# Reordering the first steps of a layer pipeline: early chunks ahead of later projections

**Profiler page.** How to read it: one execution, slowest core, us unless ns; L and a number is a source line. 1 busy time by engine, 2 the same in 40 slices (tenths; PEclk the granted TensorE clock), 3 DMA queues, 4 the chain that set the end, 5 groups by cost and what they waited for, 6 DMA issues and landing times. The chain is left out here.

```text
span 216.1 us, 3921 instructions; the slowest of 8 cores (212.3 to 216.1 us)
## 1 busy us (share of the span) xinstructions
PE 196.7 (91%) x1166; PEld 145.4 (67%) x1166; DVE 163.8 (76%) x451; ACT 143.6 (66%) x430; POOL 122.1 (57%) x153
## 2 busy tenths in 40 slices
PE   7498899996999989999999879999999899999990
PEld 6155677885789979899979646677886455454450
DVE  1279668999999999998899954748993444498925
ACT  3259698897989989899986558555998622221200
POOL 7183233599985999687773754624899211130402
PEclk9669799999999999999999979985999999999999
DMA  5998853200240004200000000000000018996011
GB/s 137 278 321 259 286 216 87 62 0 2 53 98 3 2 0 99 51 0 3 0 2 3 2 0 2 0 0 2 3 0 0 0 28 208 217 215 126 11 38 50
DMA packets 8883, 15.45 MB, mean 71 GB/s; under 512 B 1722, under 2 KB 5662, under 8 KB 8222
## 3 DMA queue, kind: packets, MB, share of 16 engines
q1 hardware_dynamic: 8352, 14.69, 25.6%
q0 software_dynamic: 112, 0.39, 1.0%
q10 hardware_dynamic: 398, 0.12, 0.2%
HBM read 12.64 MB, written 0.59 MB: 61 GB/s over the span
## 5 line engine op out<-in xcount | busy, mean ns | idle before, releaser
L1284 POOL TENSOR_TENSOR relu_sq<-relu 128x512 f32<-128x512 f32 x23 | 24.3, 1076 | 27.1 <-ACT relu L1235 27.0
L1235 ACT ACTIVATE relu<-bank 128x512 f32<-128x512 f32 x36 | 20.7, 597 | 18.8 <-PE bank L1134 18.7
L1154 PE MATMUL bank<-hid,dn 128*128 128x512 f32 x64 | 30.2, 593 | 0.0
L1401 DVE TENSOR_TENSOR hid<-bank,relu_sq 128x512 f32<-128x512 f32 x16 | 10.9, 691 | 15.2 <-PE bank L1149 15.2
L382 PE MATMUL bank<-squares,k_sq 128*128 128x128 f32 x128 | 18.0, 284 | 3.7 <-DVE k_sq L651 3.4
L503 ACT ACTIVATE x_tok<-bank,rstd 128x128 f32<-128x128 f32 x64 | 18.1, 366 | 3.6 <-issue 3.4
L778 POOL TENSOR_TENSOR diff<-x_ch_sb 128x512 f32<-128x512 f32 x16 | 19.4, 1215 | 1.8 <-ACT x_ch_sb L509 1.8
L134 POOL TENSOR_TENSOR norm_rstd<-norm_var_eps,norm_power 128x4 f32<-128x4 f32 x16 | 18.5, 1153 | 2.0
L315 PE MATMUL bank<-wd_centered,x_ch 128*128 128x128 f32 x128 | 19.1, 297 | 0.0
L1154 PEld LDWEIGHTS bank<-hid,dn 128*128 128x128 f32 x64 | 12.1, 191 | 10.4 <-issue 8.5
L402 PEld LDWEIGHTS bank<-x_tok 128*128 128x128 f32 x112 | 14.5, 191 | 6.6 <-issue 5.3
(11 more groups left out here) (217 smaller groups left out, 489.4 us busy)
## 6 DMA issues: line engine op xcount, KB each, us to landing
weights_wide<-combine_rows SPq DMA_DIRECT2D x8, 512.0 KB, 13.1
x_ch<-in_xT SPq DMA_DIRECT2D x3, 1024.0 KB, 14.0
h_stacked<-h_hi SPq DMA_DIRECT2D x24, 64.0 KB, 2.1
up_raw<-in_up SPq DMA_DIRECT2D x1, 1152.0 KB, 20.1
dn<-in_dn SPq DMA_DIRECT2D x1, 1152.0 KB, 22.3
x_ch<-in_xT SPq DMA_DIRECT2D x2, 512.0 KB, 7.4
h_stacked<-h_lo SPq DMA_DIRECT2D x12, 64.0 KB, 2.0
squares<-in_squares SPq DMA_DIRECT2D x1, 512.0 KB, 11.4
```

Of the source, the lines that this page charges most:

```text
L1154: e.matmul(O[c][:, :], m["dn"][:, j, :], src[:, :], start=(g % NB == 0), stop=(g in (NB - 1, NB2 - SB - 1)), skip_group_check=True).then_i ...
L1235: e.activation(r[g % NR][:, :], U[g % 3][:, :], ACT.Relu).then_inc(s_r, 1)
L1284: e.tensor_tensor(h2[g % NH][:, :], r[g % NR][:, :], r[g % NR][:, :], ALU.mult).then_inc(s_h2, 1)
```

**Old kernel.**

| | before |
|---|---|
| median of 3 executions | 219.56 us (219.3 to 220.69) |
| the profiled execution's own time | 217.87 us |
| span of its slowest core (core 7) | 216.1 us |
| spans of the 8 cores | 212.3 to 216.1 us |
| TensorE / VectorE / ScalarE / GpSimd busy, of the span | 91% / 76% / 66% / 57% |

**Task.**

```python
# scan block of layer 0
delta = softplus(x @ Wdelta + bdelta)
B_bar = delta * (x @ Wb + bb)
A_cum = clip(cumsum(delta * -softplus(A), axis=1), -20, 20)
h = exp(A_cum) * cumsum(B_bar * exp(-shift(A_cum)), axis=1)
x = layernorm(x + h @ Wc + bc + x @ Wd + bd)
# gated block of layer 0
xr, xk = mu_r * x + (1 - mu_r) * prev(x), mu_k * x + (1 - mu_k) * prev(x)
x = layernorm(x + sigmoid(xr @ W_r.T) * (relu(xk @ W_k.T) ** 2 @ W_v.T))
# layer 1: attention with batch-normalised branches, then 32 routed experts
x = layernorm(x + attention(x))
x = layernorm(x + experts(x))
```

**Change tried.** The lists of the first layer get another order for their first steps; one buffer is doubled, and two transfers move.

- TensorE: `delta_pre(2)` follows `y(0)` instead of preceding it, `b_pre(1)` precedes the loop, `b_pre(2)` follows `y(1)` and `turn_x1(0)`, and `delta_pre(3)` and `delta_pre(4)` stand at the end of step 2, behind `y(2)` and `k_pre(0)`.
- ScalarE: `softplus(2)` follows `squares(0)`; `softplus(3)`, `h_high(2)` and `softplus(4)` stand at the end of step 2, behind `norm1(2)`; the exponentials of part 2 stand in step 1.
- VectorE: `decay_b(2)` and `shifted_early(2)` are in step 1, `soft_sum(3)` and `soft_sum(4)` in step 3, behind `h_low(2)` and `mix(1)`.
- `expd` has two buffers.
- The squares 5 to 9 (`Wq`, `Wk`, `Wv`, `Wp`, `headmask`) are loaded behind the four parts of `x`, with a semaphore of their own, and `select` is loaded in step 5.

```diff
--- before.py
+++ after.py
@@ -43,7 +43,7 @@
 COL = {n: i for i, n in enumerate(COLS)}
 SQUARES = ["ident", "Wd", "W_r", "W_k", "W_v", "Wq", "Wk", "Wv", "Wp", "headmask"]
 SQ = {n: i for i, n in enumerate(SQUARES)}
-EARLY = 2
+EARLY, LATE = 2, 5
 STK = 3 * HID + 4
 
 
@@ -169,7 +169,7 @@
         scol = sb("scan_columns", [P, 4])
 
         acol = sb("a_columns", [P, 6])
-        absd, expd = (sb(n, [P, CH]) for n in ("abs_delta", "exp_delta"))
+        absd, expd = sb("abs_delta", [P, CH]), two("exp_delta")
         delta = sb("delta", [P, NU, CH])
         en, ep, bbar, bsh, bcum, h = (sb(n, [P, CH]) for n in (
             "exp_neg", "exp_pos", "b_bar", "b_shift", "b_cum", "scan_h"))
@@ -224,7 +224,7 @@
             "k_mm", "r_mm", "v_mm", "krelu_done", "tanh_done", "ksq_done", "vr_done", "z_done"))
         gram_mm, x2_turned, x2_copied, gram_out = (sem(n) for n in (
             "gram_mm", "x2_turned", "x2_copied", "gram_out"))
-        bp_ready, bias_added, sel_in = sem("bp_step"), sem("bias_added"), sem("select_in")
+        bp_ready, sq_late, bias_added, sel_in = sem("bp_step"), sem("squares_late_in"), sem("bias_added"), sem("select_in")
         normed_late = sem("normed_late")
         raw_mm, late_ready, weights_turned = sem("raw_v_mm"), sem("late_step"), sem("weights_turned")
 
@@ -267,9 +267,10 @@
             e.dma_start(xT[:, half:UTOK], t["xT"][:, half:UTOK]).then_inc(x_in[1], 16)
             e.dma_start(xT[:, UTOK:2 * UTOK], t["xT"][:, UTOK:2 * UTOK]).then_inc(x_in[2], 16)
             e.dma_start(m["cols"][:, :], t["cols"]).then_inc(cols_in, 16)
-            e.dma_start(m["sq"][:, EARLY:, :], t["squares"][:, EARLY:, :]).then_inc(sq_in, 16)
+            e.dma_start(m["sq"][:, EARLY:LATE, :], t["squares"][:, EARLY:LATE, :]).then_inc(sq_in, 16)
             for u in range(2, NU):
                 e.dma_start(xT[:, u * UTOK:(u + 1) * UTOK], t["xT"][:, u * UTOK:(u + 1) * UTOK]).then_inc(x_in[u + 1], 16)
+            e.dma_start(m["sq"][:, LATE:, :], t["squares"][:, LATE:, :]).then_inc(sq_late, 16)
             e.dma_start(m["bp"][:, :], t["bp"].broadcast_to([P, P])).then_inc(rows_in, 16)
             e.dma_start(m["ebias"][:, :], t["e_bias"].broadcast_to([P, NE])).then_inc(rows_in, 16)
             e.dma_start(m["gateT"][:, :], t["gateT"]).then_inc(rows_in, 16)
@@ -418,6 +419,7 @@
 
                 e.wait_ge(x2_copied, c + 1)
                 e.wait_ge(normed1, TT * (NCH - 1 + c))
+                e.wait_ge(sq_late, 16)
                 e.matmul(Y[c][:, :], sq("Wv"), m["x2T"][:, c * CH:(c + 1) * CH], start=True, stop=True).then_inc(raw_mm, 1)
 
             e.wait_ge(edges_set, 1)
@@ -428,16 +430,16 @@
             delta_pre(1)
             e.wait_ge(wd_ready, 4)
             y_x(0, 0)
-            delta_pre(2)
+            b_pre(1)
             e.wait_ge(wst_ready, 5)
             e.wait_ge(wc4_ready, 3)
             e.wait_ge(h_ones_set, 2)
             e.wait_ge(edges_set, EDGES)
             steps([
-                (3, r_pre), (("later", 5), b_pre), (("part", 0, 19), raw_v), (("part", 1, 0), b_pre),
-                (("part", 1, 19), raw_v), (("part", 2, 1), b_pre), (0, y), (("part", 3, 0), delta_pre), (3, value),
-                (("part", 4, 1), delta_pre), (1, turn_x1), (("part", 0, 21), turn_weights), (2, k_pre), (6, gram),
-                (6, turn_x2)
+                (3, r_pre), (("later", 5), b_pre), (("part", 0, 19), raw_v), (("part", 1, 19), raw_v), (0, y),
+                (("part", 2, 0), delta_pre), (3, value), (1, turn_x1), (("part", 2, 1), b_pre),
+                (("part", 0, 21), turn_weights), (2, k_pre), (("part", 3, 2), delta_pre), (("part", 4, 2), delta_pre),
+                (6, gram), (6, turn_x2)
             ])
             e.wait_ge(dn_in, 16)
 
@@ -452,14 +454,13 @@
             def soft_exp(i):
                 at = part(i)[2]
                 e.wait_ge(s_abs, i + 1)
-                if i > 1:
-                    e.wait_ge(s_delta, i)
-                e.activation(expd[:, at], absd[:, at], ACT.Exp, scale=-1.0).then_inc(s_exp, 1)
+                need(e, s_delta, i - 1)
+                e.activation(expd[i % 2][:, at], absd[:, at], ACT.Exp, scale=-1.0).then_inc(s_exp, 1)
 
             def soft_ln(i):
                 at = part(i)[2]
                 e.wait_ge(s_exp, i + 1)
-                e.activation(expd[:, at], expd[:, at], ACT.Ln, bias=1.0).then_inc(s_ln, 1)
+                e.activation(expd[i % 2][:, at], expd[i % 2][:, at], ACT.Ln, bias=1.0).then_inc(s_ln, 1)
 
             def softplus(i):
                 soft_abs(i)
@@ -556,16 +557,13 @@
             exp_neg(0)
             soft_ln(1)
             exp_pos(0)
-            soft_abs(2)
-            soft_exp(2)
             exp_neg(1)
-            soft_ln(2)
             exp_pos(1)
             steps([
-                (3, tanh_r), (("part", 4, 2), softplus), (0, squares), (("later", 2), h_high),
-                (("part", 2, 2), h_high), (("part", 3, 0), softplus), (1, copy_x1), (("later", 4), exp_neg),
-                (2, relu_k), (("part", 2, 1), exp_pos), (5, norm2), (("part", 2, 0), exp_neg), (6, copy_x2),
-                (("later", 4), exp_pos), (0, norm1), (("part", 0, 21), copy_weights)
+                (3, tanh_r), (0, squares), (("part", 2, 0), softplus), (("later", 2), h_high), (1, copy_x1),
+                (("part", 2, 1), exp_neg), (("later", 4), exp_neg), (2, relu_k), (5, norm2), (6, copy_x2),
+                (("later", 4), exp_pos), (0, norm1), (("part", 2, 1), exp_pos), (("part", 3, 2), softplus),
+                (("part", 2, 2), h_high), (("part", 4, 2), softplus), (("part", 0, 21), copy_weights)
             ])
             e.wait_ge(up_in, 16)
 
@@ -580,7 +578,7 @@
                 u, _, at = part(i)
                 e.wait_ge(s_pos, i + 1)
                 e.wait_ge(s_ln, i + 1)
-                e.tensor_tensor(delta[:, u, at], delta[:, u, at], expd[:, at], ALU.add).then_inc(s_delta, 1)
+                e.tensor_tensor(delta[:, u, at], delta[:, u, at], expd[i % 2][:, at], ALU.add).then_inc(s_delta, 1)
 
             def soft_sum(i):
                 soft_max(i)
@@ -726,19 +725,17 @@
             soft_add(1)
             decay_sums(1)
             decay_b(1)
-            soft_max(2)
             shifted_early(1)
             state_sums(1)
-            soft_add(2)
             state_early(1)
+            soft_sum(2)
             decay_sums(2)
             e.wait_ge(cols_in, 16)
             steps([
-                (("scan", 4), decay_b), (("part", 2, 3), h_low), (("part", 0, 5), center_bp),
-                (("scan", 5), decay_sums), (3, square_k), (2, mix), (4, stats2), (("part", 0, 20), center_late),
-                (("part", 2, 0), shifted_early), (("later", 2), h_low), (("part", 2, 2), state_early),
-                (("part", 4, 2), soft_sum), (3, gate), (("part", 3, 1), soft_sum),
-                (("scan", 3), state_sums), (3, residual)
+                (("part", 2, 1), decay_b), (("later", 4), decay_b), (("part", 2, 3), h_low), (("part", 0, 5), center_bp),
+                (3, square_k), (2, mix), (("part", 3, 3), soft_sum), (("scan", 5), decay_sums), (4, stats2),
+                (("part", 4, 3), soft_sum), (("part", 0, 20), center_late), (("part", 2, 1), shifted_early),
+                (("later", 2), h_low), (("part", 2, 2), state_early), (3, gate), (("scan", 3), state_sums), (3, residual)
             ])
             c = NCH - 1
             e.wait_ge(n2.rstd_done, NCH)
@@ -808,9 +805,12 @@
             e.wait_ge(wst_rest, 1)
             e.tensor_tensor(wst[:, :], wst_raw[:, :], wst_part, ALU.subtract).then_inc(wst_ready, 1)
             e.tensor_copy(m["identb"][:, :], sq("ident")).then_inc(ident_cast, 1)
-            e.dma_start(m["sel"][:, :, :], t["select"]).then_inc(sel_in, 16)
+            def load_select(_):
+                e.dma_start(m["sel"][:, :, :], t["select"]).then_inc(sel_in, 16)
+
             e.wait_ge(edges_set, EDGES)
             steps([
+                (("part", 0, 5), load_select),
                 (6, root2), (1, root1), (2, difference), (("later", 2), state),
                 (("later", 3), shifted)
             ])
```

**Forecast.** Chains between engines hold 15 to 40 us, then VectorE, then TensorE and VectorE nearly without gaps. Terms of 1.1 plus 2.9 less 0.91 us give about 3 us behind; about 1.3 us stay: 220.8 us, range 217.8 to 223.2 us.

**After the run.** The kernel now needs 1.8% more time.

| | before | after |
|---|---|---|
| median of the executions | 219.43 us (218.06 to 220.69, 4) | 223.62 us (222.13 to 224.98, 4) |
| ratio, 95% interval | | 1.0175 (1.0113 to 1.0236) |
| the profiled execution's own time | 217.87 us | 223.0 us |
| span of its slowest core | 216.1 us (core 7) | 221.2 us (core 3) |

The kernel became slower by 4.2 us.

What follows compares the result with a forecast made beforehand.

Steps and rivals of the forecast that it cites:

- no change: Whole kernel: time within 1% of the kernel before, chance 0.48.
- About 3 us behind at 40 us: First layer at 40 us: h_low 1.1 us later plus 2.9 us owed, less 0.91 us, about 3 us behind.
- first term: VectorE's h_low(2) in the first layer: starts about 1.1 us later.
- The 0.91 us that the forecast took off: VectorE's earlier wait for TensorE ahead of the gate, 0.91 us, subtracted from the lag at 40 us.
- h_high(2) ends at 33.3 us and VectorE waits some 4 us: Behind norm1(2) and softplus(3), h_high(2) ends at 33.3 us; VectorE waits some 4 us instead of 0.57 us.
- Chunk 0's first mix about 3 us earlier: VectorE, first layer: mix about 3 us earlier, filling part of the 2.54 us wait for diff.
- y(1) 2.5 us, y(3) 1 to 2 us earlier: TensorE, first layer: moved projections leave the way, y(1) about 2.5 us earlier, y(3) 1 to 2 us.
- 1.7 us are given back: 40 to 115 us: VectorE's 0.24 us idle and perhaps half of 2.89 us recovered; about 1.3 us stay.
- nothing is given back, 222.5 us: Rival after 40 us: no lag recovered, TensorE having only 1.43 us idle from 60 to 115 us; no separate chance.

**Why the prediction missed.**

The main cause of the slower time is one place in ScalarE's order. The change puts `h_high(2)`, the rounding of the scan state of part 2, behind `norm1(2)` and `softplus(3)`; `h_low(2)` on VectorE, the remainder of that rounding, needs its result, and VectorE, which runs in order, stands 5.3 us there (median of the cores; 0.3 us before) with chunk 0's square and chunk 1's mix ready or nearly ready behind it. With this one stage put back and all else of the change kept, the kernel took 219.98 us, 1.0032 of the kernel before (0.9993 to 1.0072), where the change had taken 223.62 us, 1.0175 of it; on the same chip a kernel that differs from the changed one only by six more matmuls of ones at the start took 223.72 us. So, with the other stages as the change has them, 3.6 of the 4.2 us hang on that stage. Part of the 3.6 us may be a better clock: that kernel had 10.3 us at 1.2 GHz up to 30 us and none from there to 45 us, the changed one 13.8 and 2.3 us, and one core of each with the same clock up to 30 us differ by 2.3 us from `decay_b(2)` to the layer's end. And the old place of this stage does not help in every order: two kernels that had it and further stages back stayed at 223.89 and 224.14 us.

Step by step, against the forecast:

- Forecast was 220.8 us, with 217.8 to 223.2 us as the range and most weight on "no change"; measured was 223.62 us, outside the range.
- "About 3 us behind at 40 us": this is the step that failed, by its size. Its first term, that `h_low(2)` starts 1.1 us later, was mis-sized: it started 3.9 us later (37.0 against 33.2 us, medians of the cores). With the two soft sums that VectorE then owes (forecast 2.9 us; their four passes took 2.8 us on core 3) this makes 6.8 us; VectorE's second residual ended 6.3 us later (50.8 against 44.4 us). VectorE's waits up to there grew from 4.9 to 11.4 us, which is 6.5 us. The 0.91 us that the forecast took off was a wait of one core; the median core had none there.
- "h_high(2) ends at 33.3 us and VectorE waits some 4 us": the mechanism was right, and the moment held only for a core with a good clock. On core 7, whose clock rose early, `h_high` ended at 33.5 us, the wait was 4.50 us and the second residual came 3.7 us later than before. On the median core `h_high(2)` started at 36.4 us, against 32.5 us before.
- "Chunk 0's first mix about 3 us earlier": it started at 29.5 us, against 29.4 us before. Its input no longer held it, but VectorE did, which stood 4.2 us for `b_pre(2)` in front of it.
- "y(1) 2.5 us, y(3) 1 to 2 us earlier": y(1) ended 1.8 us earlier (24.0 against 25.8 us, medians), y(2) 0.5 us later (30.8 against 30.3 us) and y(3) 2.6 us later (39.3 against 36.7 us). The sum left out the projection `b_pre(2)`, which now stands behind y(1): VectorE waited 4.2 us for it (1.4 us before); this is one reason why `h_low(2)` came so late. It also took TensorE's passes at the full clock, which the kernel before had most of the time behind 20 us and the changed one did not: 13.8 against 9.5 us at 1.2 GHz between 10 and 30 us, and 2.3 against 0.0 us between 30 and 45 us.
- "1.7 us are given back": the forecast lag at the end of the layer was 1.3 us. Measured were 4.6 us (131.6 against 127.0 us, medians), so 1.7 us of the lag were gone by then; that this is the forecast figure is luck, as by the means of the cores it is 0.9 us (5.7 us of lag become 4.8 us). On core 7, 3.7 us of lag at the second residual were 3.8 us at the layer's end: there nothing was given back.
- The rival "nothing is given back, 222.5 us" had the direction but took the same 3 us for the debt.
- The moved transfers cost nothing that was seen: they are all in the kernel that took 219.98 us.

Two things that looked like the main cause were not. The late places of the projections, softplus and soft sums of parts 3 and 4: with all of them and `h_high(2)` late in the old head, the kernel took 220.95 us, 1.5 us over the kernel before (1.0044, 0.9996 to 1.0092), and with all of them and `h_high(2)` back in the new head it took 223.89 us. The low clock at the start: with the matmuls of ones at the start left out of both kernels, TensorE had 2.1 and 4.0 us at 1.2 GHz between 10 and 30 us instead of 9.5 and 13.8, and the change still cost 3.7 us (222.95 against 219.21 us; 3.3 us against the kernel before on the same chip).

What is open is how the parts add up. The length of the wait at `h_low(2)` is not its price: 5.8 us of it in the old head cost 1.5 us of time, 5.3 us in the new head 3.6 us. When `h_low(2)` starts differs between them: in the old head 0.6 us later than before the change (33.8 against 33.2 us), since chunk 0's mix had come 3.9 us earlier, and in the new head 3.9 us later. Putting back `b_pre(2)` as well as `h_high(2)` took 224.14 us (on a chip where the kernel before took 220.45 us). VectorE then stood 2.8 us for a third moved stage, ScalarE's `exp_neg(2)`, ahead of `shifted_early(2)`; chunk 0's mix stood behind it, so TensorE stood 1.43 us ahead of chunk 0's k projection, and its clock fell to 1.2 GHz for 5.6 us (mean of the cores) behind 30 us. Besides, what follows the first layer took about 90.4 us on all eight cores in the profiled execution, where six cores of the changed kernel took 86.5 us; by the end of the layer it was 1.8 us better than the changed kernel. With the gap filled by matmuls of ones the fall was 0.8 us and the layer ended 2.4 us earlier, but the times, 219.68 to 236.93 us, lie too far apart to tell what it is worth. No kernel with all three stages back was run.

**What to carry to other kernels.**

When a stage is moved in an engine's fixed order, look for the stage of another engine that waits for it with ready work behind it, and place the producer by that, not by its own engine's convenience: here one copy of 0.62 us behind 3 us of other work was worth 3.6 us. When one such wait is removed, look at the next stage of the same engine: here the wait moved on to another moved stage. Bringing a chain forward on one engine can leave a gap in front of the next chain, and on TensorE a gap can cost more than its length: behind one of 1.43 us the k projection and the projections of parts 3 and 4 took 5.64 instead of 2.95 us. So read the granted clock beside the waits, over all cores. And take the sum of a head's terms from several cores, since one core's clock can be the lucky one.

**What the runs showed of the hardware.**

- Six matmuls of ones at the start (3.81 us of TensorE in the first 5 us) did not keep the clock up but made it worse: with them TensorE had 9.5 us at 1.2 GHz between 10 and 30 us (mean of the cores), without them 2.1 us. In the changed kernel it was 13.8 us with six, 7.0 us with twelve and 4.0 us without. (These are one execution each; other kernels with six had 6.6 to 11.0 us.) The clock read 1.00 while TensorE had nothing to do in the first 5 us, and again while it started on the projections; this window is of core 2 of the kernel before without those matmuls:

```profile
0.00:5.00 5.00, 0.00 (x0) 0.00 (x0) 1.02 (x12) 1.89 (x4) 4.13 (x10) 1.00 0.56 112
5.00:10.00 5.00, 1.93 (x16) 0.68 (x16) 1.51 (x6) 1.30 (x3) 1.19 (x4) 1.00 1.00 302
10.00:15.00 5.00, 4.50 (x32) 2.78 (x36) 2.73 (x6) 1.99 (x5) 3.70 (x10) 1.00 0.96 296
```

- TensorE may stay at 1.2 GHz while it is almost always busy: 9.79 of 10 us in the window from 20 to 30 us of core 3 in the kernel after, at 0.50. ("TensorE: Matmul & The Clock Gate" in the Trainium skill, section "What's actually happening", says that the default state is throttled and activity releases it. This window and the one above, 1.00 with no matmul, differ from that, and the measurement decides.)
- The k projection of chunk 0 (two passes) took 2.04 or 2.05 us on seven of eight cores where TensorE had stood 1.2 to 1.4 us in front of it, and 1.02 to 1.07 us on all eight with four matmuls of ones in that gap. A wait is not the only thing ahead of a low clock: with the late stages moved in the old head, three cores took 1.84 to 1.92 us for it with no wait in front.
- What follows the first layer took a core either 86.4 to 87.4 us or 89.6 to 90.5 us, within one execution, by the granted clock there: in the kernel after 86.5 us on six cores (0.99 or 1.00 from 132 to 215 us) and 90.4 or 90.5 us on two (0.94). As the metric is the slowest of eight cores, this alone moves single executions by up to 3.9 us.
